# Squares of q and k on VectorE, split context matmuls and a re-ordered output projection in a 2-layer local-attention stack

**Profiler page.** One profiled execution on the slowest core, in us unless ns is written; L12 is line 12 of the kernel. 1 busy time (PEld: TensorE's weight loads), 2 busy tenths in 40 slices (PEclk: granted clock), 3 DMA queues, 4 the chain that ended last, 5 costly groups with the idle time before them and its releaser, 6 DMA issues.

```text
span 2375.5 us, 32390 instructions; the slowest of 8 cores (2356.8 to 2375.5 us)
## 1 busy us (share of the span) xinstructions
PE 2120.9 (89%) x9936; PEld 852.7 (36%) x9936; DVE 1093.7 (46%) x1591; ACT 1158.3 (49%) x1409; POOL 731.4 (31%) x958
## 2 busy tenths in 40 slices
PE   4999999999997777778999999997777999999995
PEld 2422222222223422223444444442222344444443
DVE  3756666666636547757222222125666522222213
ACT  4489999999991237775222111014677422221100
POOL 1332222222205446651213311225664121321100
PEclk8999999999999899989999999999898999999996
DMA  8231110100026400021553455420003163545437
GB/s 212 37 54 23 25 26 14 23 14 14 18 76 159 134 9 10 6 41 25 86 89 60 79 74 78 99 36 10 10 5 54 28 103 56 89 77 79 79 60 256
DMA packets 64483, 144.17 MB, mean 61 GB/s; under 512 B 7488, under 2 KB 12096, under 8 KB 64320
## 3 DMA queue, kind: packets, MB, share of 16 engines
q0 software_dynamic: 45376, 84.95, 24.1%
q1 hardware_dynamic: 18944, 57.14, 8.0%
HBM read 201.83 MB, written 16.78 MB: 92 GB/s over the span
## 4 chain that ended last, share of the span: by engine, by line
PE 70%; DMA 9%; DVE 7%; issue 6%; ACT 6%; POOL 1%; DVEq 0%; SPq 0%; ACTq 0%; POOLq 0%
PE SC L1604 23%; PE CX L689 8%; PE CX L1695 6%; PE FL L575 6%; PE FL L1695 6%; PE SC L675 6%; PE FL L1008 3%; DMA x1s<-xt 3%; ACT E L728 2%; PE SC L972 2%; PE SC L512 2%; DMA out<-xr 2%; DMA wqk<-wq_t 2%; PE FL L1243 1%; DVE u L1035 1%
## 5 line engine op out<-in xcount | busy, mean ns | idle before, releaser
L1604 PE MATMUL SC<-hn,w 128*128 128x512 bf16 x2752 | 599.5, 380 | 8.9 <-DMA w<-w1g_t 4.8
L728 ACT ACTIVATE E<-SC,negB 128x1024 bf16<-128x1024 f32 x512 | 543.8, 1122 | 37.6 <-PE SC L675 32.8
L1604 PEld LDWEIGHTS SC<-hn,w 128*128 128x128 bf16 x2752 | 269.4, 98 | 337.1 <-issue 15.7
L1631 DVE SCALAR_TENSOR_TENSOR h<-SC,params,gg 128x512 bf16<-128x512 f32 (+1 forms) x176 | 132.1, 750 | 459.9 <-ACT gg L1615 450.4
L1615 ACT ACTIVATE gg<-SC,params 128x512 bf16<-128x512 f32 x168 | 115.3, 687 | 432.5 <-PE SC L1604 432.5
L689 PE MATMUL CX<-E,va 128*128 128x512 bf16 x1024 | 303.6, 381 | 1.7 <-DVE CB L753 0.9
L675 PE MATMUL SC<-qT,kT 64*128 64x512 bf16 x1024 | 200.7, 387 | 6.1 <-ACT E L728 2.0
L575 PE MATMUL FL<-hT,wqk 128*128 128x512 bf16 x512 | 182.0, 394 | 15.1 <-DMA wqk<-wq_t 15.1
L611 POOL TENSOR_TENSOR sq<-qraw 128x512 bf16<-128x512 bf16 x64 | 66.5, 1038 | 342.9 <-DVE qraw L586 342.9
L1695 PE MATMUL CX<-h,w 128*128 128x512 bf16 x704 | 156.4, 382 | 2.6 <-DMA w<-w_t 2.6
L1695 PE MATMUL FL<-h,w 128*128 128x512 bf16 x704 | 154.6, 379 | 0.0
(11 more groups left out here) (152 smaller groups left out, 2661.8 us busy)
## 6 DMA issues: line engine op xcount, KB each, us to landing
w<-w_t POOLq DMA_DIRECT2D x64, 352.0 KB, 5.7
w<-w1a_t POOLq DMA_DIRECT2D x84, 256.0 KB, 4.9
w<-w1g_t POOLq DMA_DIRECT2D x84, 256.0 KB, 4.4
ctxT<-x SPq DMA_DIRECT2D x16, 512.0 KB, 13.0
xt<-x SPq DMA_DIRECT2D x16, 512.0 KB, 4.7
x1s<-xt SPq DMA_DIRECT2D x16, 512.0 KB, 5.5
xr<-x1s SPq DMA_DIRECT2D x16, 512.0 KB, 5.6
out<-xr SPq DMA_DIRECT2D x16, 512.0 KB, 6.3
```

What stands on the lines that cost most here:

```text
L728: e.activation(E[n % 4], SC[n % 2], AF.Exp, bias=negB[:, g % 2:g % 2 + 1], scale=0.125).then_inc(*ex.up(g, n))
L1604: m = e.matmul(ps, w1[w1_slot(ms, k)][:, c * 128:(c + 1) * 128], hn[:, c, hf * 512:(hf + 1) * 512], start=c == 0, stop=c == 7)
L1631: e.scalar_tensor_tensor(h2[r, u, hf * 512:(hf + 1) * 512], SC[0][r, b], b1a_sb[r, l, u:u + 1], gg[n % 2][r, :], ALU.add, ALU.mult).then_i ...
```

**Old kernel.**

| stretch of the slowest core | us | PE busy | DVE busy | ACT busy | POOL busy | TensorE clock |
|---|---|---|---|---|---|---|
| 1630 to 1680 (local attention, layer 1) | 50 | 35.69 | 32.80 | 35.03 | 37.14 | 0.93 |
| 1680 to 1730 (the same) | 50 | 40.61 | 31.99 | 33.91 | 30.22 | 0.83 |
| 1730 to 1785 (the same) | 55 | 38.66 | 38.56 | 39.62 | 34.70 | 0.94 |
| 765 to 785 (output projection) | 20 | 13.55 | 12.02 | 5.63 | 12.98 | 1.00 |

**Task.**

```python
x = x + attn(layernorm(x))                  # full attention, 16 heads; ctx @ Wo + bo
x = x + ffn_stack(layernorm(x))             # DEPTH = 2 layers:
def _layer(x, wqkv, qs, ksc, wo, lg, lb, w1, b1, w2, b2):
    h = shift_token(x)                      # second half of the features comes one token later
    q, k, v = split(h @ wqkv)               # 8 heads of 64
    q = l2norm(q) * qs                      # needs the sum of squares over each head's 64 features
    k = l2norm(k) * ksc
    q, k = rotary_xpos(q, k)
    o = local_attention(q, k, v)            # window 512: own window (causal) and the one before
    x = x + o @ wo
    h = layernorm(shift_token(x)) * lg + lb
    a, g = split(h @ w1 + b1)
    return x + (a * gelu(g)) @ w2 + b2
```

**Modification.** Squares: in the two local layers they are computed by VectorE directly behind the copy and the cosine product. Context matmuls of local attention: 64 columns of V and 64 columns of a constant tile of ones are the weights of separate matmuls, whose outputs go to the two halves of the partitions; context and denominator then stand on the same partitions, so that the logarithm is one instruction instead of two, and so is the scaling. The memset of the ones in V is gone. Evictions of a context slice stand in units 5, 11, 15 and 3 of a pass instead of 5, 10, 15 and 2, and the scaling two units behind each. Output projection: the bias is added to the first four x tiles before the end of full attention, the fourth x tile is loaded with the first three, and the normalised tile is written by ScalarE into two alternating buffers instead of by VectorE into one. The diff leaves out declarations and the same re-ordering of the scaled mean in the first norm.

```diff
         lng_sb, lnb_sb = layers(120, 8), layers(136, 8)
         qs_sb, qsr_sb, ks_sb, ksr_sb = [par[:, a:a + 2] for a in (152, 154, 156, 158)]
+        ones = SB("ones", [128, 64], BF16)
         eps5 = SB("eps5", [128, 1], F32); eps18 = SB("eps18", [128, 1], F32)
         ln125 = SB("ln125", [128, 1], F32)
...
         wvo = SB("wvo", [128, DC, 1024], BF16, outer)
         h0 = SB("h0", [128, 1024], F32, outer)
+        fourth = contextlib.ExitStack()
+        h0s = [h0, SB("h0b", [128, 1024], F32, fourth)]
+        fourth.close()
         CA = SB("CA", [128, 512], F32, outer); CB = SB("CB", [128, 512], F32, outer)
         lden = SB("lden", [128, 512], F32, outer); rden = SB("rden", [128, 512], F32, outer)
...
-            if ph == 0:
-                e.wait_ge(*bst.at(ph, t))
-                e.tensor_scalar(nmean[:, t % 2:t % 2 + 1], bnm[:, t % 2, 0:1], -1.0, None, ALU.mult,
-                                ALU.bypass).then_inc(*bst.up(ph, t, "neg"))
+            e.wait_ge(*bst.at(ph, t))
+            e.tensor_scalar(nmean[:, t % 2:t % 2 + 1], bnm[:, t % 2, 0:1], -1.0, None, ALU.mult,
+                            ALU.bypass).then_inc(*bst.up(ph, t, "neg"))
 
         def act_row_rstd(e, ph, t):
             e.wait_ge(*bst.at(ph, t))
             e.activation(lnv[:, t % 2:t % 2 + 1], bnm[:, t % 2, 1:2], AF.Ln,
                          bias=eps5).then_inc(*rlv.up(ph, t))
             e.wait_ge(*rlv.at(ph, t))
-            e.activation(rstd[:, t % 2:t % 2 + 1], lnv[:, t % 2:t % 2 + 1], AF.Exp,
-                         scale=-0.5).then_inc(*rrs.up(ph, t))
+            i = t % 2
+            e.activation(rstd[:, i:i + 1], lnv[:, i:i + 1], AF.Exp, scale=-0.5).then_inc(*rrs.up(ph, t))
+            e.wait_ge(*bst.at(ph, t, "neg"))
+            e.wait_ge(*rrs.at(ph, t))
+            e.activation(nmr[:, i:i + 1], rstd[:, i:i + 1], AF.Identity,
+                         scale=nmean[:, i:i + 1]).then_inc(*rrs.up(ph, t, "mean"))
+            e.wait_ge(*rrs.at(ph, t, "mean"))
 
         def dve_ln1(e):
+            e.memset(ones, 1.0).then_inc(*ini.up("ones"))
             e.memset(eps5, 1e-5).then_inc(*ini.up("eps5"))
             e.memset(eps18, 1e-18).then_inc(*ini.up("eps18"))
...
-                        for t in range(3):
-                            sp_x_again(e, t)
                         e.wait_ge(*qk_out.at(7, 7))
                         e.wait_ge(*qk_nrm.at(7, 7))
+                        for t in range(4):
+                            sp_x_again(e, t)
                         sp_tables(e, 0)
             for t in range(NT):
-                if t + 3 < NT:
+                if 4 <= t + 3 < NT:
                     sp_x_again(e, t + 3)
                 e.wait_ge(*x1.at(t, 1))
                 e.dma_start(x1s_d[t * 128:(t + 1) * 128, :], XT[t % 4]).then_inc(*x1_st[t % 4].up(t, by=16))
 
+        def pool_x_bo(e, t):
+            e.wait_ge(*xo_ld[t % 4].at(t))
+            e.tensor_tensor(XT[t % 4], XT[t % 4], b_rep, ALU.add).then_inc(*xbo.up(t))
+
         def pool_oproj(e):
+            e.wait_ge(*bor.at("bo"))
+            for t in range(4):
+                pool_x_bo(e, t)
 
             e.wait_ge(*cx_mm.at(7, 3))
             e.memset(xfT[:, :, 0:1], 0.0).then_inc(*col0.up("xf"))
@@ -842,11 +853,9 @@
             e.wait_ge(*cx_out.at(7, 3, 1))
             for h in range(3):
                 pool_wqi(e, 0, h)
-            e.wait_ge(*bor.at("bo"))
-            for t in range(NT + 3):
-                if t < NT:
-                    e.wait_ge(*xo_ld[t % 4].at(t))
-                    e.tensor_tensor(XT[t % 4], XT[t % 4], b_rep, ALU.add).then_inc(*xbo.up(t))
+            for t in range(1, NT + 3):
+                if 4 <= t < NT:
+                    pool_x_bo(e, t)
                 if t >= 3:
                     e.wait_ge(*xf_ev.at(t - 3, 1))
                     n = 1 + (t - 3) * 128
@@ -874,32 +883,31 @@
                         e.wait_ge(*cx_ev.at(7, 3, 1))
                     for c in range(DC):
                         m = e.transpose((CX, FL)[t % 2][:, c * 128:(c + 1) * 128],
-                                        h0[:, c * 128:(c + 1) * 128], idf)
+                                        h0s[t % 2][:, c * 128:(c + 1) * 128], idf)
                     m.then_inc(*h0_tp.up(t - 2))
 
         def dve_oproj(e):
-            for t in range(NT + 1):
-                if t < NT:
-                    e.wait_ge(*xbo.at(t))
-                    for h in range(2):
-                        e.wait_ge(*wo_mm.at(t, h))
-                        sl = slice(h * 512, (h + 1) * 512)
-                        e.tensor_tensor(XT[t % 4][:, sl], SC[t % 2][:, sl], XT[t % 4][:, sl],
-                                        ALU.add).then_inc(*x1.up(t, h))
-                    e.wait_ge(*x1.at(t, 1))
-                    dve_row_stats(e, 1, t, XT[t % 4])
-                if t >= 1:
-                    e.wait_ge(*rrs.at(1, t - 1))
-                    if t >= 2:
-                        e.wait_ge(*h0_tp.at(t - 2))
-                    e.tensor_scalar(h0, XT[(t - 1) % 4], bnm[:, (t - 1) % 2, 0:1],
-                                    rstd[:, (t - 1) % 2:(t - 1) % 2 + 1], ALU.subtract,
-                                    ALU.mult).then_inc(*h0_rdy.up(t - 1))
+            for t in range(NT):
+                e.wait_ge(*xbo.at(t))
+                for h in range(2):
+                    e.wait_ge(*wo_mm.at(t, h))
+                    sl = slice(h * 512, (h + 1) * 512)
+                    e.tensor_tensor(XT[t % 4][:, sl], SC[t % 2][:, sl], XT[t % 4][:, sl],
+                                    ALU.add).then_inc(*x1.up(t, h))
+                e.wait_ge(*x1.at(t, 1))
+                dve_row_stats(e, 1, t, XT[t % 4])
 
         def act_oproj(e):
             for t in range(NT + 2):
                 if t < NT:
+                    i = t % 2
                     act_row_rstd(e, 1, t)
+                    if t == 1:
+                        e.wait_ge(*cx_out.at(7, 3, 1))
+                    if t >= 2:
+                        e.wait_ge(*h0_tp.at(t - 2))
+                    e.activation(h0s[i], XT[t % 4], AF.Identity, bias=nmr[:, i:i + 1],
+                                 scale=rstd[:, i:i + 1]).then_inc(*h0_rdy.up(t))
                 if t >= 2:
                     e.wait_ge(*h0_tp.at(t - 2))
...
-        def pool_qi_square(e, l, p, j):
+        def dve_qi_square(e, l, p, j):
             before = prev_pair(l, p, j)
             e.wait_ge(*qi_raw.at(l, p, j, 0))
...
                     dve_qi_raw(e, l, 0, i - 1)
+                    dve_qi_square(e, l, 0, i - 1)
                 if 2 <= i <= 9:
                     dve_qi_sin(e, l, 0, i - 2)
...
-                if 1 <= i <= 8:
-                    pool_qi_square(e, l, 0, i - 1)
                 if i >= 2:
...
-            if M == 0:
-                e.wait_ge(*vi_one.at(l))
+
             for k, (kc, q0, n, col, w) in enumerate(parts):
+                first, final = m == FIRST_UNIT[s], m == LAST_UNIT[s] and k == len(parts) - 1
                 for h in range(2):
-                    i = e.matmul(CX[:, h * 512 + q0:h * 512 + q0 + n], vi[:, p, kc, h:h + 2, :].rearrange("p a d -> p (a d)"),
-                                 exps(M)[:, h, col:col + n],
-                                 start=m == FIRST_UNIT[s],
-                                 stop=m == LAST_UNIT[s] and k == len(parts) - 1)
+                    e.matmul(CX[64 * h:64 * h + 64, q0:q0 + n], vi[:, p, kc, 2 * h, :],
+                             exps(M)[:, h, col:col + n], start=first, stop=final)
+                for h in range(2):
+                    i = e.matmul(CX[64 * h:64 * h + 64, 512 + q0:512 + q0 + n], ones,
+                                 exps(M)[:, h, col:col + n], start=first, stop=final)
             if m == LAST_UNIT[s]:
                 i.then_inc(*ci_mm.up(l, p, s))
 
@@ -1207,23 +1207,20 @@
             e.wait_ge(*ci_ev.at(l, p, s))
             if before:
                 e.wait_ge(*ci_out.at(*before, 1))
-            CAi, CBi, rdi = ctx_bufs(p)
-            e.activation(rdi[0:64, :], CAi[64:128, :], AF.Ln).then_inc(*di_l.up(l, p, s, 0))
-            e.activation(rdi[64:128, :], CBi[0:64, :], AF.Ln).then_inc(*di_l.up(l, p, s, 1))
-            e.wait_ge(*di_l.at(l, p, s, 1))
+            _, CBi, rdi = ctx_bufs(p)
+            e.activation(rdi, CBi, AF.Ln).then_inc(*di_l.up(l, p, s))
+            e.wait_ge(*di_l.at(l, p, s))
             e.activation(rdi, rdi, AF.Exp, scale=-1.0).then_inc(*di_r.up(l, p, s))
 
         def dve_ictx_scale(e, l, p, s):
             e.wait_ge(*di_r.at(l, p, s))
             e.wait_ge(*ci_ev.at(l, p, s))
-            CAi, CBi, rdi = ctx_bufs(p)
-            for h, c in ((0, CAi), (1, CBi)):
-                r = slice(64 * h, 64 * h + 64)
-                e.tensor_tensor(cxi[r, p, s * 512:(s + 1) * 512], c[r, :], rdi[r, :],
-                                ALU.mult).then_inc(*ci_out.up(l, p, s, h))
-
-
-
+            CAi, _, rdi = ctx_bufs(p)
```

(29 more changed lines are left out.)

**Effect.** The kernel now needs 1.7% less time.

The changed kernel takes 2338.3 us (median) against 2377.11 us on the same chip; the ratio is 0.9829 (95% interval 0.981 to 0.9849), so 1.7% less. One of the four executions of the changed kernel (2439.64 us) fell in the slower state that programs on all cores have at times; ratios and comparisons leave such executions out, and the other three took 2334.57 to 2339.2 us. The forecast of 2361 us had the direction but less than half of the size, and 2338.3 us lies under its range.

What follows compares the result with a forecast made beforehand. The prediction took the kernel as a chain of stages, the output projection bound by its store and local attention by VectorE's loop. 2376.5 - 4.5 (projection start) - 15 (six passes) - 2 (memset) + 6 (weight loads) = 2361 us, between 2343 and 2382.

Steps and rivals of the forecast that it cites:

- the forecast's mechanism: Local attention: VectorE's loop sets the time; four evictions or scalings per head pair move behind the sine product, shortening their rounds.
- 6.5 us a pass: Local attention: gain from two pieces of 1.0 us and two of 1.7 moved, plus two scalings shortened by 0.7 us.
- a pure cost: Local attention: eight squares added to VectorE's loop at 0.5 us each, 4 us, leaving net 2.5 us gained per pass.
- charged 6 us for them: Local attention's split context matmuls: column halves overlap as score pairs do; 6 us added for twice the weight loads.
- the strongest way to slower: Context matmuls: column halves do not overlap, some 30 us more TensorE per layer, half hidden, 2391 us; slower in all 0.14.
- 2 us for the memset: Local layers: removing the 3.5 us memset of the ones may give 1 us per layer, 2 us in the sum.
- 4.5 us forecast: Output projection's start: first VectorE sum no longer waits for three DMA issues and GpSimd's 2.39 us bias add; 4.5 us once.
- Its period: Output projection: tiles follow at about 6 us because SyncE waits for a 5.58 us store before reloading the buffer; this stays.

**Why the prediction was wrong.**

**The main cause.** The changed kernel is 39 us faster (2338.3 against 2377.11 us), and the gain lies in local attention, in the six passes that prepare q and k for the next head pair: 42.8 us a pass in place of 50.2, 44 us in all. There the time is set by a round, one 512-column piece of q or k, that goes from VectorE's copy and cosine product through its scaled output and sine product to TensorE and back. The round fell from 5.93 to 4.89 us, because three things left it or got shorter. None of the three makes up the gain alone:

| part | six passes (us) | whole kernel (us) |
|---|---|---|
| evictions and scalings moved, alone on the kernel before | 25.7 less | 14 less |
| squares moved, alone on the kernel before | 3.9 less | 2 less |
| changed kernel, evictions and scalings put back | 18.5 more | 5 more |
| changed kernel, squares put back | 17.0 more | 13 more |
| changed kernel, context matmuls whole again | 10.4 more | 12 more |

The figures of the whole kernel against the changed one are uncertain by 8 to 10 us each (an estimate from the 95% intervals); those of the passes are from one profiled execution of each kernel, all 8 cores.

1. *Evictions and scalings moved behind the sine product.* Alone on the kernel before, this took the round to 5.35 us and the six passes from 301.1 to 275.4 us. In the passes it is the largest part, and here the forecast's mechanism held. The forecast had 6.5 us a pass for it together with the single scaling (its terms add up to 6.7); alone it is 4.3 us a pass.

2. *The squares, where the forecast failed.* It booked them as a pure cost: eight of 0.5 us in a loop that VectorE sets, 4 us a pass. The duration was nearly right, 0.55 us. The step that failed is that nothing was put on the other side. While GpSimd squared, VectorE multiplied two operands from SBUF for q or k, and that product took 1.19 us on average; with the square off GpSimd it takes 0.69 us. The two side by side in the kernel before, with a sine product behind them (start us, us, instruction):

```profile
1659.96 1.04 POOL L1044 TENSOR_TENSOR sqi<-qri 128x512 bf16<-128x512 bf16 x1
1660.15 1.39 DVE L1070 TENSOR_TENSOR ki<-u,rn 128x512 bf16<-128x512 f32 x1
...
1662.67 0.74 DVE L1035 SCALAR_TENSOR_TENSOR u<-FL,params,sq 128x512 f32<-128x512 f32 x1
```

   With the squares alone moved, the kernel ran at 0.999 of before, neither gain nor loss beyond 2 us (0.7 us a pass gained by the trace), and with them put back on GpSimd the changed kernel lost 13 us, 2.8 us a pass. Against the +4 us booked, that is an error of 4.7 to 6.8 us a pass, or 28 to 41 us over six passes, more than the 23 us by which the forecast missed. The profile before showed it: the product had a mean of 1087 to 1187 ns, the sine product of the same size 740 to 744. The forecast took 1.1 us as that instruction's price and did not ask who ran beside it.

   The Trainium skill, in "GPSIMD Engine Reference", section 1, lists GpSimd's SBUF interfaces as shared with VectorE, with contention for VectorE instructions that have two SBUF inputs or run in a two-port mode. The traces agree: a product of two SBUF operands takes 0.686 us alone and 1.217 us beside a GpSimd square, a product with an operand from PSUM takes 0.74 us either way (403 cosine products beside the square in the kernel before).

3. *The split context matmuls.* The forecast charged 6 us for them and named as the strongest way to slower that column halves would not overlap, for 2391 us. They overlap: the four matmuls of a unit of 512 columns take 0.62 us, the two whole ones took 0.59, and TensorE's time in context matmuls over the kernel is 92.4 us split and 91.3 us whole. "TensorE: Matmul & The Clock Gate", Part 3, in the Trainium skill has matmuls in different column groups running together, and the trace agrees. What the split brings was undersized: by the forecast's own terms (two scalings a pass shortened by 0.7 us, 2 us for the memset, 6 us charged) it was worth about 4 us. With the matmuls whole again the kernel lost 12 us, since a reciprocal of two logarithms and a scaling of two instructions push the next copy back (2.12 against 1.79 us from the sine product on).

**What was right.** The output projection: 4.5 us forecast; behind the last scaling its first sum came 4.6 us earlier (0.03 in place of 4.67 us) and the stage took 3.2 us less. Its period stayed with the store: one every 5.82 us before and every 5.86 us after. The 1 us per layer for the memset was not measured by itself.

**What was missed on the other side.** The forecast put nothing down for the last pass of each layer. It has no q and k to prepare, and with the evictions moved alone on the kernel before the two last passes took 91.0 us in place of 78.2. The traces show why: the first context matmul of the next slice waits for the eviction of the one before, and these waits came to 15.1 us in the two last passes, where the kernel before has 5.4 us. With the evictions of the changed kernel back in their old units they fell from 12.9 to 4.5 us, the two last passes took 74.7 us in place of 82.4, and the whole kernel lost only 5 us by it, although the other six passes lost 18.5.

**What stays open.** The parts do not add up. Moving the squares gave 2 us alone and 13 us with the rest in place. The trace of the squares moved alone shows a wait of 0.81 us for ScalarE's reciprocal between the product and the sine product, which would swallow a gain ahead of it; over all rounds that wait grew from 0.13 to 0.19 us a round, and that this is the whole reason was not tested. In the changed kernel the way to the sine product is 0.29 us shorter than with the squares put back, although square and product together take the same (1.16 against 1.18 us). Of that, 0.12 us is waiting: with the squares back, VectorE waits 0.07 us a round for GpSimd's sum in front of the product and 0.10 us for TensorE in front of the sine product, in the changed kernel 0 and 0.06 us. The rest was not isolated. Nor do the runs separate what a GpSimd instruction costs by slowing VectorE from what its own time costs GpSimd's masks and sums: a copy and a multiply added there cost 21 and 27 us, and the round grew by about as much as VectorE's square and product did. GpSimd's masks were slowed as well, from 0.43 us on average to 0.51 and 0.50 us, and what that costs was not measured by itself.

**What to carry to other kernels.**

Before booking an instruction as a cost when it moves between GpSimd and VectorE, compare the mean of its VectorE neighbours with the same form elsewhere: in this kernel one with two SBUF operands took 1.1 to 1.2 us where its size takes 0.7, because a GpSimd instruction ran beside it, and that time came back when the instruction moved. Find the round that sets a stage, and put work nobody waits for in its gap rather than ahead of the step that the next engine waits for; it is hidden only as far as the gap reaches. A place that is right in passes with much work can be wrong in a last pass without it. A part measured alone and the same part taken out of the finished kernel can differ severalfold, as the squares did (2 and 13 us); measure both.

**What the runs showed of the hardware.**

- A GpSimd copy with one source (128 by 896, bf16, 1.0 us) slows VectorE as well: the bf16 square of VectorE took 0.98 us where it overlapped the copy only (48 squares), and 0.415 us with nothing beside it. In the changed kernel it took 0.807 us where it lay beside GpSimd's f32 sum for over 0.3 us (97 squares), so the square that moved to VectorE is itself slowed there.
- The slowing goes both ways. GpSimd's masks slow VectorE little: 0.575 us for squares that lay beside a mask only, for over 0.3 us (33 squares). But the mask pays: alone one takes 0.41 us, and those that overlapped VectorE's scaled product took 0.80 us in the kernel before (263 masks) and 0.55 us in the changed one (221). All masks together take 110 us of GpSimd before and 96 us in the changed kernel. GpSimd's square and its f32 sum kept their length in the kernel before, 1.03 to 1.05 and 1.25 to 1.28 us.
- A bf16 product of 512 columns takes VectorE 0.41 us alone, where the product of f32 operands takes 0.69; with 8 columns it takes 0.15 us alone and 0.40 us beside GpSimd's sum.
